# A recurrent kernel's set-up re-ordered, its first gates spread on TensorE, and matmuls on zeros added to its last two blocks

**Trace summary.** How to read it: one execution, slowest core, us unless ns; L and a number is a source line. 1 busy time by engine, 2 the same in 40 slices (tenths; PEclk the granted TensorE clock), 3 DMA queues, 4 the chain that set the end, 5 groups by cost and what they waited for, 6 DMA issues and landing times.

```text
span 1254.1 us, 53718 instructions
## 1 busy us (share of the span) xinstructions
PE 1209.1 (96%) x22316; PEld 1179.8 (94%) x22316; DVE 897.3 (72%) x5772; ACT 444.5 (35%) x2246; POOL 72.3 (6%) x55
## 2 busy tenths in 40 slices
PE   5899999999999999999999999999999999999875
PEld 5789999999999999999999999999999999999864
DVE  4347777777777777777777777777777777777655
ACT  1023333333333333333333333333333333333322
POOL 3310000000000000000000000000000000000000
PEclk8799999999999999999999999999999999999855
DMA  8501001111100011011001111001111110111000
GB/s 332 219 24 28 18 14 28 29 29 28 29 21 10 28 28 29 28 28 28 4 27 29 29 28 29 29 6 26 29 28 29 29 28 6 26 28 25 7 6 6
DMA packets 44228, 44.90 MB, mean 36 GB/s; under 512 B 7736, under 2 KB 40768, under 8 KB 42704
## 3 DMA queue, kind: packets, MB, share of 16 engines
q1 hardware_dynamic: 42416, 39.80, 11.1%
q10 hardware_dynamic: 1344, 1.08, 0.3%
q0 software_dynamic: 224, 0.59, 0.2%
HBM read 36.75 MB, written 4.72 MB: 33 GB/s over the span
## 4 chain that ended last, share of the span: by engine, by line
PE 94%; DMA 2%; DVE 2%; ACT 1%; issue 1%; SPq 0%; POOL 0%; DVEq 0%; POOLq 0%
PE bank L379 52%; PE gate_rh L379 32%; PE gate_z L379 11%; DMA gates<-gates_t 1%; DMA gates_t<-comb_rows 1%; DVE state L1014 0%; DMA sw<-in_sw 0%; ACT rg L722 0%; DVE rhp L998 0%; ACT hin L722 0%; POOL expn L346 0%; DVE osb L943 0%; SPq L253 0%; DVE ge L900 0%; DVE zin L1008 0%
## 5 line engine op out<-in xcount | busy, mean ns | idle before, releaser
L379 PE MATMUL gate_rh<-state,whp 128*128 128x8 f16 x6144 | 250.6, 167 | 13.8 <-DVE state L1014 13.8
L379 PEld LDWEIGHTS gate_rh<-state,whp 128*128 128x128 f16 x6144 | 234.9, 97 | 27.9 <-DVE state L1014 16.1
L722 ACT ACTIVATE rg<-gate_rh 128x16 f32<-128x16 f32 x512 | 94.2, 184 | 463.4 <-PE gate_rh L379 463.4
L379 PEld LDWEIGHTS gate_rh<-rhp,whp 128*128 128x128 f16 x6144 | 229.6, 96 | 15.5 <-DVE rhp L998 10.4
L379 PE MATMUL gate_rh<-rhp,whp 128*128 128x8 f16 x6144 | 236.7, 167 | 7.4 <-DVE rhp L998 7.4
L998 DVE SCALAR_TENSOR_TENSOR rhp<-rg,hist 128x16 f16<-128x16 f32 x512 | 89.7, 175 | 167.4 <-ACT rg L722 158.9
L379 PE MATMUL gate_z<-state,whp 128*128 128x16 f16 x4096 | 180.5, 177 | 0.0
L379 PE MATMUL bank<-ge,rw 128*128 128x128 f32 x1024 | 166.5, 293 | 4.7 <-DVE ge L900 4.7
L722 ACT ACTIVATE zg<-zsum 128x16 f32<-128x16 f32 x512 | 110.5, 216 | 167.2 <-DVE zsum L1003 167.2
L379 PE MATMUL bank<-xt,rw 128*128 128x128 f32 x1024 | 167.4, 293 | 0.7 <-DVE sa L881 0.7
L1008 DVE TENSOR_SCALAR zin<-zg,nsscale 128x16 f32<-128x16 f32 x512 | 120.4, 235 | 55.9 <-ACT zg L722 38.6
(11 more groups left out here) (152 smaller groups left out, 1585.6 us busy)
## 6 DMA issues: line engine op xcount, KB each, us to landing
gates<-gates_t SPq DMA_DIRECT2D x30, 512.0 KB, 5.3
aw<-in_aw SPq DMA_DIRECT2D x4, 2048.0 KB, 20.6
xt<-in_xT SPq DMA_DIRECT2D x32, 128.0 KB, 5.1
out<-osb SPq DMA_DIRECT2D x32, 128.0 KB, 4.0
rw<-in_rw SPq DMA_DIRECT2D x2, 1024.0 KB, 11.2
sw<-in_sw SPq DMA_DIRECT2D x3, 512.0 KB, 6.2
gates<-gates_t ACTq DMA_DIRECT2D x2, 512.0 KB, 10.3
wh<-in_wh SPq DMA_DIRECT2D x3, 256.0 KB, 7.9
```

The lines of the kernel that those rows point to most:

```text
L379: return pe.matmul(o, w, x, start=start, stop=stop, skip_group_check=True)
L722: return act.activation(o, i, f, **kw)
```

**Old kernel.**

- median of 3 runs: 1256.75 us (1255.55 to 1257.06)
- the profiled execution, its own time: 1256.6 us
- span in the profile: 1254.1 us
- busy: PE, PEld, DVE, ACT, POOL: 1209.1, 1179.8, 897.3, 444.5, 72.3 us
- chain that ended last: PE 94%; DMA 2%; DVE 2%; ACT 1%; issue 1%
- mean granted TensorE clock: 0.961 of full speed

**Computes.**

```python
# layer 0: shared branch, and top-2 of 8 experts
shared_out = (silu(x @ sw1.T) * (x @ sw3.T)) @ sw2.T
s = sigmoid(x @ router_w.T + t_emb @ router_t_w.T)
_, topk_idx = top_k(s + router_bias, 2)
gates = s_sel / (sum(s_sel) + EPS)                 # combine: (tokens, 8), zero but for the two
H = gelu(einsum('nd,ehd->enh', x, rw1))
O = einsum('enh,edh->end', H, rw2)
x = x + (shared_out + einsum('end,ne->nd', O, combine)) / 3
# layer 1: a gate from cond through two small matrices; its transforms cancel to a product
gate = sigmoid(silu(cond @ W1.T + b1) @ W2.T + b2)
# layer 2: layernorm(cond) -> gelu -> W2 (256 x 8192) makes low-rank weights a1, b1, a2, b2
mid = gelu(x @ base_down + (x @ a2) @ b2.T);  out = mid @ base_up.T + a1 @ (b1.T @ mid)
# layer 3, for each of 512 steps
Z = sigmoid(xz + H @ Whz.T + bhz);  R = sigmoid(xr + H @ Whr.T + bhr)
H_tilda = tanh(xh + R * H @ Whh.T + bhh)
H = Z * H + (1 - Z) * H_tilda;      Y = H @ Whq.T + bhq
```

**Change tried.** It has these parts:

- Set-up order: both of the first routers' scores come first on TensorE, then layer 0 of block 0 (`shared_up`, `gated_up`, the experts), with the small matrices of layer 1 and of `adapt` between its parts. `adapt(0)` stands inside layer 0 of block 1, and layers 1 and 2 of block 0 stand between the parts of block 1's layer 0, which gets an accumulator bank of its own. The router of block 2 stands ahead of block 1's output matmuls.
- The gates of blocks 0 and 1 go to all partitions by eight matmuls each: a column of `comb`, broadcast, as weights, against the identity. No HBM transfer is left for them; VectorE multiplies from PSUM. Blocks 2 and later keep the transfer.
- Loads: twelve of them are issued by ScalarE and not by SyncE, and the order of the others is changed.
- The scaling and the first half of the split of the recurrent weights move from GpSimd to ScalarE; some memsets move to VectorE.
- Seven matmuls on zeros stand at the very start of TensorE's list.
- In the last two blocks, where a step has no other work in a gap, TensorE runs matmuls on zeros (128x512, bf16) into an unused bank: one or two between Z and H, three between steps.

```diff
+WARM = 7
-GATE_OPS = 14
+GATE_OPS = 13
...
@@ loads (SyncE)
             sp.dma_start(cond[:], a["cond"]).then_inc(cond_in, 16)
-            sp.dma_start(rtw[:], a["rtw"]).then_inc(l0_in, 16)
-            sp.dma_start(rw[:], a["rw"]).then_inc(l0_in, 16)
             load_x((0, 0), 0)
-            load_x((0, 1), 1)
             sp.dma_start(sw1[:], a["sw1"]).then_inc(l0w_in, 16)
...
             sp.dma_start(rw1[:], a["rw1"]).then_inc(l0r_in, 16)
+            sp.dma_start(sw2[:], a["sw2"]).then_inc(l0o_in, 16)
+            sp.dma_start(rw2[:], a["rw2"]).then_inc(l0o_in, 16)
             for g in range(3):
                 sp.dma_start(wh[:, g], a["wh"][g]).then_inc(rec_in, 16)
...
@@ GpSimd
-            pool.wait_ge(scales_done, 1)
-            for g in range(3):
-                pool.tensor_scalar(wrest[:, g], wh[:, g], wscale[:, g:g + 1], None, ALU.mult).then_inc(split_w, 1)
-            pool.wait_ge(split_w, 3)
-            pool.tensor_copy(whp[:, 0], wrest[:]).then_inc(split_w, 1)
-            pool.wait_ge(split_w, 4)
+            pool.wait_ge(w_scaled, 6)
             pool.tensor_tensor(whp[:, 1], wrest[:], whp[:, 0], ALU.subtract).then_inc(split_w, 1)
+            pool.wait_ge(gating, GATE_OPS + 1)
+            exp_scores((0, 2))
             pool.wait_ge(wx_in, 16 * 3)
...
@@ TensorE, matmuls on zeros
+            def keep_busy(times):
+                for n in range(times):
+                    mm(A1[:, :], zeros[:, 0:P], zeros[:], True, True)
...
@@ between_z_h
+                if has_l23 and not has_l0 and s in (0, 1, 4, 7, 8, 9):
+                    keep_busy(1)
+                if not has_l0 and (s >= 10 or not has_l23):
+                    keep_busy(2)
...
@@ between_steps
+                if not has_l0 and (s >= 10 or not has_l23 and s > 0 or s in (2, 3, 5, 6)):
+                    keep_busy(3)
...
@@ TensorE, set-up
+            def spread(m):
+                pe.wait_ge(gating, count(m, GATE_OPS))
+                for group in (1, 0):
+                    for e in range(4):
+                        i = mm(spread_ps[group][:, e * TOK:(e + 1) * TOK],
+                               comb[:, 4 * group + e:4 * group + e + 1].to_broadcast([P, P]), ident[:], True, True)
+                    i.then_inc(spread_done, 1)
...
+            def warm(times):
+                for n in range(times):
+                    mm(gate_rh[0][:, :], zeros[:, 0:P], zeros[:], True, True)
+
+            pe.wait_ge(blank, 1)
+            warm(WARM)
...
+            scores(m0, 0)
+            scores(m1, 1, 1)
             pe.wait_ge(ident_in, 16)
...
+            pe.wait_ge(setup_dve, 4)
+            shared_up(m0, 0)
+            gated_up(m0, 0)
+            pe.wait_ge(l1_in, 32)
...
+            spread(m0)
+            experts_47(m0, 0)
+            experts_03(m0, 0)
...
-            gated_up((0, 0), 0)
-            experts_up((0, 0), 0)
-
-            pe.wait_ge(setup_act, 3)
+            out_shared(m0, l0_ps)
+            out_47(m0, l0_ps)
+            pe.wait_ge(setup_dve, 8)
             pe.wait_ge(peaks_dve, 5)
             mm(gate_rh[0][0:4, 0:P], peak[:], ident[:], True, True).then_inc(peaks_pe, 1)
+            out_03(m0, l0_ps)
             pe.wait_ge(peaks_dve, 7)
...
+            shared_up(m1, 1)
+            pe.wait_ge(zeroed, 3)
+            pe.wait_ge(setup_act, 3)
             adapt(0)
-            l0_whole_b((0, 0))
+            gated_up(m1, 1)
             pe.wait_ge(low_dve, 1)
             for k in range(KC):
                 i = mm(gate_rh[0][:, k * P:(k + 1) * P], low[:, 0, k * P:(k + 1) * P], ident[:], True, True)
             i.then_inc(lowT_pe, 1)
-
-            shared_up((0, 1), 1)
-            gated_up((0, 1), 1)
-            experts_up((0, 1), 1)
-            l0_whole_b((0, 1))
-            pe.wait_ge(pe47_done, 2)
-            scores((0, 2), 0)
-
-            m0 = (0, 0)
+            spread(m1)
             pe.wait_ge(l2_in, 32)
-            pe.wait_ge(x1_done, 2)
             mid_base(m0)
             pe.wait_ge(ready_dve, 4)
             low_in_rank(x2, u_done)
+            experts_47(m1, 1)
+            experts_03(m1, 1)
+            scores((0, 2), 0, 2)
+            out_shared(m1, l0_ps1)
+            out_47(m1, l0_ps1)
             adapt(1)
+            pe.wait_ge(ge03_done, 2)
+            l0_out(0, "r", (0, 1, 2, 3), o=l0_ps1)
             pe.wait_ge(low_dve, 2)
             mid_low(m0)
...
+            l0_out(1, "r", (0, 1, 2, 3), done=l0_done, o=l0_ps1)
             up_base(m0)
...
@@ ScalarE, set-up
-            def comb_to_dram(r):
...
-                act.dma_start(gates_dram, comb_rows[:]).then_inc(comb_out, 16)
...
-            def gates_to_all(r):
...
-                act.dma_start(gates[:], gates_dram.rearrange("(q e) j -> q e j", q=QUADS)[:, 0:EXPERTS]
-                              .partition_broadcast(P)).then_inc(gates_in, 16)
-
+            act.dma_start(rtw[:], a["rtw"]).then_inc(l0_in, 16)
+            act.dma_start(rw[:], a["rw"]).then_inc(l0_in, 16)
+            act.dma_start(xt[:, 1], a["xT"][:, :, TOK:2 * TOK]).then_inc(x_in[1], 16)
+            act.dma_start(lnab[:], a["lnab"]).then_inc(ad_in, 16)
+            act.dma_start(aw1[:], a["aw1"]).then_inc(ad_in, 16)
...
+            act.wait_ge(scales_done, 1)
+            for g in range(3):
+                func(wrest[:, g], wh[:, g], ACT.Copy, scale=wscale[:, g:g + 1]).then_inc(w_scaled, 1)
+            for g in range(3):
+                func(whp[:, 0, g], wh[:, g], ACT.Copy, scale=wscale[:, g:g + 1]).then_inc(w_scaled, 1)
...
@@ VectorE, set-up
-            def times_gate(m, group, mine, done):
...
+            def times_spread(m, group, mine, done):
                 dve.wait_ge(mine, count(m, 1))
-                dve.wait_ge(gates_in, 16 * (m[1] + 1))
...
+                dve.wait_ge(spread_done, 2 * m[1] + 2 - group)
+                dve.tensor_tensor(ge[:, group], pe_e[:, group], spread_ps[group][:, :], ALU.mult).then_inc(done, 1)
```

More of the change, by code:

```diff
@@ L210, in build @@
         zeroed = sem("zeroed")
+        blank = sem("blank")
+        spread_done = sem("spread_done")
+        rows_ready = sem("rows_ready")
+        w_scaled = sem("w_scaled")
         bits_set = sem("bits_set")
@@ L333, in _ @@
             pool.tensor_tensor(lnv[:, 2:3], lnv[:, 0:1], lnv[:, 1:2], ALU.pow).then_inc(setup_pool, 1)
-            pool.memset(zeros[:], 0.0).then_inc(zeroed, 1)
+            pool.memset(ah[:], 0.0).then_inc(zeroed, 1)
             pool.wait_ge(zeroed, 1)
-            pool.memset(ah[:], 0.0).then_inc(zeroed, 1)
+            pool.memset(um[BR:P], 0.0).then_inc(zeroed, 1)
             pool.wait_ge(zeroed, 2)
-            pool.memset(um[BR:P], 0.0).then_inc(zeroed, 1)
+            pool.memset(vm[0:BR], 0.0).then_inc(zeroed, 1)
             pool.wait_ge(zeroed, 3)
-            pool.memset(vm[0:BR], 0.0).then_inc(zeroed, 1)
-            pool.wait_ge(zeroed, 4)
             def exp_scores(m):
@@ L401, in up_chunks, with l0_out @@
                     i.then_inc(done, 1)
-            def l0_out(half, kind, chunks, start=False, done=None):
+            def l0_out(half, kind, chunks, start=False, done=None, o=l0_ps):
                 for n, c in enumerate(chunks):
@@ L406, in l0_out @@
                     g = gs[:, c * TOK:(c + 1) * TOK] if kind == "s" else ge[:, c // 4, c % 4 * TOK:(c % 4 + 1) * TOK]
-                    i = mm(l0_ps[:, half], w[:, c, half * P:(half + 1) * P], g, start and n == 0, False)
+                    i = mm(o[:, half], w[:, c, half * P:(half + 1) * P], g, start and n == 0, False)
                 if done is not None:
@@ L605, in gated_up, with experts_47, experts_03, out_shared @@
                 up_chunks(A3, sw3, par, range(4), a3_done, True)
-            def experts_up(m, par):
+            def experts_47(m, par):
                 pe.wait_ge(l0r_in, 16)
-                pe.wait_ge(score_in, 2)
                 up_chunks(E47, rw1, par, range(4, 8), ex47_done, True)
+            def experts_03(m, par):
                 pe.wait_ge(sa_done, count(m, 1))
                 up_chunks(A1, rw1, par, range(0, 4), ex03_done, True)
-            def l0_whole_b(m):
+            def spread(m):
[5 more added lines that the diff above has]
+                    i.then_inc(spread_done, 1)
+            def out_shared(m, o):
                 pe.wait_ge(gs_done, count(m, 1))
                 pe.wait_ge(l0o_in, 32)
-                l0_out(0, "s", (0, 1, 2, 3), start=True)
-                l0_out(1, "s", (0, 1, 2, 3))
+                l0_out(0, "s", (0, 1, 2, 3), start=True, o=o)
+                l0_out(1, "s", (0, 1, 2, 3), o=o)
+            def out_47(m, o):
                 pe.wait_ge(ge47_done, count(m, 1))
-                l0_out(0, "r", (4, 5, 6, 7))
-                l0_out(1, "r", (4, 5, 6, 7))
+                l0_out(0, "r", (4, 5, 6, 7), o=o)
+                l0_out(1, "r", (4, 5, 6, 7), o=o)
+            def out_03(m, o):
                 pe.wait_ge(ge03_done, count(m, 1))
-                l0_out(0, "r", (0, 1, 2, 3))
```

(166 more changed lines are left out.)

131 lines of the change are left out of this document (26 added, 105 removed).

**Effect.** Faster: a run takes 1.5% less time than it did.

The changed kernel takes 1237.93 us (median, 1236.23 to 1239.14) against 1256.9 us for the kernel before beside it: ratio 0.9848, 95% interval 0.9836 to 0.9859, 19 us less. The profiled execution took 1237.86 us, with a span of 1235.5 us.

The account below looks back on a forecast made before the run. The prediction held that two stretches matter, the set-up before the first recurrent step (TensorE's own work once the HBM trip goes) and the last two blocks at low clock: 1256.75 - 13 - 7 = 1236.75, rounded to 1237 us; range 1229 to 1247 us.

Parts of the forecast that it names:

- 13 us from an earlier first step: Set-up: the first recurrent step was expected at 65 us instead of 78.46 us, minus 13.
- 7 us from the last two blocks: Last two blocks: if the clock holds, gains together 8 us, counted as 7 since some zeros overrun their gap.
- 52 us of the old work: Set-up: TensorE's 58.55 us busy at clock 0.87 was estimated as 52 us at a denser, faster clock.
- 4 us of spreading: Set-up: the 16 matmuls against the identity that replace the first two blocks' HBM trips were estimated at 4 us.
- no wait: Set-up: with a start near 8 us, TensorE would not wait, giving 64 us; weights land well before.
- 3 and 2 us supposed: Last block but one: three projecting steps give 3 us, the other filled steps 2, if the clock holds.
- 1 us was supposed: End of the last block: the last output matmuls give 1 us if the clock holds.
- 2 us were supposed for some 20 of them: Last two blocks: some 20 empty steps give 0.1 us each, 2 us, if the clock holds.
- The 1 us taken off for zeros that overrun their gaps: Last two blocks: the gain of 8 us was counted as 7, as some zeros overrun their gap.
- The ways to end slower: Whole kernel: a clock fall despite zeros and a new set-up wait together give 1279 us; slower had chance 0.04.
- The feared fall of the clock under the zeros: Last two blocks: the clock falls all the same; each of 22 steps with zeros grows by about 1 us.
- a new wait in the set-up: Set-up: a new wait eats its gain; with the clock's fall this gives 1279 us, slower having chance 0.04.

**Why the prediction was right, and where its terms were not.**

The forecast of 1237 us met 1237.93 us, 19 us less than before. Its two sums, 13 us from an earlier first step and 7 us from the last two blocks, came out as 11.34 us and 6.78 us in the traces. With the matmuls on zeros of the last two blocks alone taken out of the changed kernel, it took 1243.62 us and the clock fell again, so the two sums are separate, as supposed. That the forecast came within 1 us is in part luck: in each sum, terms that were too large and too small offset one another, as is told below.

**The main cause, behind the larger sum: the gates of the first two blocks no longer go through HBM while the weights load.** In the kernel before, the write and the read back took 22.8 us, and the output matmuls of the first block waited for them until 44.90 us, with the 64 records of `adapt` (the making of layer 2's low-rank weights) between:

```profile
21.23 7.16 DMA gates_t<-comb_rows
...
31.99 6.27 PE L379 MATMUL gate_rh<-aw,ah 128*32 128x256 f32 x64 [5.79 <-DMA aw<-in_aw]
...
44.90 6.72 PE L379 MATMUL bank<-ge,rw 128*128 128x128 f32 x32 [4.66 <-DVE ge L900]
```

The first step's begin is the clean measure, in the kernel before, the changed one, and each of the two with the other's way for the gates:

| first recurrent step at | old set-up | new set-up |
|---|---|---|
| gates by HBM, issued by ScalarE | 78.46 us | 80.73 us |
| gates by 16 matmuls | 72.33 us | 67.12 us |

The spreading matmuls gave 6.1 us in the old set-up, and taking them out of the new one cost 13.6 us (1251.42 us in all). The new set-up by itself gave nothing: it was 2.3 us worse than the old, little more than the 1.45 us by which profiles of one and the same set-up differed. It gives 5.2 us only once the gates come quickly. The likely reason, which no run tests apart, is that its order puts the output matmuls of the first block, and all of the second block, behind those gates (TensorE then stood for 13.79 us), while the old one had `adapt` between (and stood for 4.66 us). So a good half of the set-up's gain is the trip alone, and the rest needs both. The new set-up is several things (the order, the loads moved to ScalarE, the scaling on ScalarE, seven matmuls on zeros at the start); the runs did not part them.

**Step by step, the set-up.** The prediction put a start near 8 us, 52 us of the old work and 4 us of spreading, no wait, and with 1 us more a first step at 65 us. The first large matmul ran at 7.37 us. From there to 67.12 us are 59.75 us: 7.1 us of waits and 52.6 us of work. So the work was 3.4 us less than supposed, which hid a part of the step that failed, "no wait". TensorE stood for 6.59 us before the spreading. VectorE's router needed the router's bias (4 KB), which took 12.58 us from issue to landing at 16.98 us, and then took 3.2 us for its own steps. The change had put that load seventh on ScalarE's queue, and no term of the sum asked when it lands; on SyncE's queue, in the kernel before, it had taken 6.3 us.

The wait cost more than its length. The granted clock was 0.50 from 16 to 24 us, and the eight spreading matmuls behind the wait took 3.58 us, where those of the second block took 1.79 us at 1.00; the 32 records of the experts after them took 4.33 us against 3.57 us. These 2.5 us stand in the 52.6 us of work.

Moving the load ahead on its queue did not win the 4 us expected of it: the first step came at 65.94 us. The second block of x, pushed back by it, was then awaited for 7.66 us, and the first matrix of `adapt`, pushed back as well, held VectorE from the router's steps until 17.81 us. So behind the one late load stood two others. The DMA was full in that stretch (a share of 0.98 from 10 to 20 us); whether a less full DMA, or TensorE's list in another order, would have removed the wait, no run tried. By the Trainium skill, DMA: Bandwidth & Descriptors, section "Issuing engines are not separate DMA queues", transfers started by different engines run on the same 16 DMA engines and interleave, so another issuing engine saves only issue time; the trace agrees, in that a load of 4 KB issued by ScalarE, apart from the weights that SyncE issues, took 12.58 us.

**Step by step, the last two blocks.** The mechanism was right: with the gaps filled, the granted clock stayed at 1.00 (2.4 GHz), where it had been 0.51, nearly all at the lower level (1.2 GHz). The Trainium skill, TensorE: Matmul & The Clock Gate, Part 1, names the same two levels and has the half rate follow from idleness; this case's runs agree, at 1.00 with the zeros and 0.50 without. The division of the gain was wrong, though the sum was nearly right:

- In the last block but one, the steps with projections gave 2.8 us and those with fp32 matmuls of layer 2 gave 1.9 us, against 3 and 2 us supposed. Eight such records take 1.14 us at full clock and 2.05 us at half.
- The output matmuls gave 1.76 us, 0.84 us between the first two steps of the last block and 0.92 us at the end; 1 us was supposed, as only the last ones had been counted.
- The empty steps gave about 0.01 us each (2.199 us before, 2.185 us after, over 13 steps), not 0.1 us. This term was mis-sized: 2 us were supposed for some 20 of them, and a few tenths came. With the zeros of the last block alone left out, its clock fell to 0.50 and the same steps took 2.193 us.
- The 1 us taken off for zeros that overrun their gaps was not there: the empty steps with zeros were no longer than those without.

What an empty step consists of is seen with and without zeros. In the changed kernel, the matmuls of the reset gate R begin at 1187.08 us, the sigmoid reads them at 1187.71, the matmuls of the new state begin at 1188.16, the tanh at 1188.75, the scan that makes the state at 1188.99, the next step at 1189.27. With the zeros of the last two blocks taken out, at half clock, the same intervals are 0.63, 0.45, 0.60, 0.23 and 0.28 us:

```profile
1204.75 0.60 PE L367 MATMUL gate_rh<-state,whp 128*128 128x8 f16 x12 [0.55 <-DVE state L1043]
...
1205.38 0.18 ACT L743 ACTIVATE rg<-gate_rh 128x16 f32<-128x16 f32 x1 [0.96 <-PE gate_rh L367]
...
1206.94 0.60 PE L367 MATMUL gate_rh<-state,whp 128*128 128x8 f16 x12 [0.55 <-DVE state L1043]
```

They are those of full clock within 0.02 us. The step is a chain over TensorE, ScalarE and VectorE, and its twelve fp16 matmuls of 8 columns took 0.59 us at full clock and 0.60 us at half; why they are no shorter at full clock is not shown. The fp32 matmuls paid for the clock: those of 128 columns in the last blocks, and in the set-up also eight records of 8 columns, 0.96 us at 1.00 and 1.71 us at 0.50.

**The ways to end slower.** The feared fall of the clock under the zeros did not happen. The other, a new wait in the set-up, did: it was 6.59 us long, and the one load moved ahead won back at most 1.2 us of it.

**What to carry to other kernels.**

A small result that must reach all partitions while the weights are loading is better kept off the DMA: here a 16 KB write and its read back took 23 to 24 us, and eight matmuls did the same for a block in 3.6 us at a granted clock of 0.50, in 1.8 us at 1.00. Before a set-up is re-ordered, each small load that the new first steps need wants a landing time, since here moving one ahead on its queue only changed which one was late. Filling idle gaps to hold the clock pays by the fp32 matmuls that follow, so count those, and nothing was gained at steps whose length is set by a chain over several engines.

**What had not been expected of the hardware.**

- A recurrent step of 32 small fp16 matmuls took 2.19 to 2.20 us at a granted clock of 1.00 and of 0.50 alike.
- A transfer of 16 KB to HBM, issued at 29.26 us by SyncE behind its loads, took 16.40 us; issued by ScalarE at 19.40 us it took 8.62 us. The read back of 512 KB then took 4.83 us at a DMA share of 0.55, when the weights had landed, and 15.49 us at a share of 1.02, while they were landing.
- The same set-up reached its first step at 67.12, 66.66 and 65.67 us in three profiles, with the wait for the first gates at 6.59, 6.05 and 4.49 us, and the 30 blocks up to the last but one took 1092.81, 1092.00 and 1091.50 us in them. So a difference of 1 us, as that of the last block's zeros, is seen in the pieces of the trace and not in the medians.
